# Expert weights copied to fixed places, one loop for pair and mixed steps, rings of 6, 3 and 3

## The chip, the cores and the metric

The kernel runs on one core of a Trainium2 chip. Its metric is the time of one execution on the device in microseconds, here the median of three runs. The engines are called as in the profile: PE is the matrix engine (PEld its weight loads), DVE the vector engine, ACT the scalar engine, POOL GpSimd, and SP the engine that only issues DMAs here.

## The reference, cut to what matters

The reference is one decoder layer over 32 sequences of 128 tokens with 128 features: a state space mixer, a cross attention over 77 context rows, and a mixture of 16 experts of which each token takes four. Each part is added to its input and normalized. The change lies in the experts alone:

```python
diff = x[:, :, None, :] - keys
logits = -jnp.sum(diff * diff, axis=-1) + jnp.einsum('bld,ed->ble', x, rw) + rb
topv, topi = jax.lax.top_k(logits, 4)
w = jax.nn.softmax(topv, axis=-1)
hidden = jax.nn.gelu(jnp.einsum('bld,efd->blef', x, w1) + b1, approximate=False)   # f = 512
exp_out = jnp.einsum('blef,edf->bled', hidden, w2) + b2
sel = jnp.take_along_axis(exp_out, topi[..., None], axis=2)
fused = jnp.sum(w[..., None] * sel, axis=2)
```

The kernel computes only the four chosen experts of each token.

## The kernel before, in words

Up to about 347 us the mixer, the attention and the routing run in groups of four sequences. Each token leaves four rows of 130 numbers in DRAM (`rows_dram`): its features as a high and a low 16-bit half, its weight and the place where its result belongs. Rows of one expert stand together. The weights of all 16 experts lie in SBUF as `w1_hi`, `w1_lo` and `w2_16`, in 16 bits.

Then the experts run in 72 steps of 256 rows. 64 of them are pair steps: all 256 rows belong to one expert. The last 8 are mixed steps: two single blocks of 128 rows, each with an expert of its own. Which rows and which expert a step takes is planned on the device: `step_row` holds the first row and `step_words` four expert numbers to a word. An engine reads these into registers (`read_plan`, `read_experts`) and computes addresses from them (`bass.ds(ex, 1)`).

One step j goes through the engines like this:

- SP loads its rows into `xg[j % 8]` (`load_rows` L448, `load_singles` L461). A buffer is free when the results of step j-8 have been scattered, so SP waits on `parts_sent` first.
- PE turns the rows (`turn`, four transposes, L1514), and DVE copies them out (`turned`, L1191).
- PE multiplies with w1 (`up`, for each of four 128-row parts of the hidden layer three matmuls through the helper `three`, L1291 to L1293). ACT applies gelu and makes the high half of the first two parts (`gelus`, L772 and L778; in mixed steps `gelus_mixed`, L788 and L795, twice as many of half the width). DVE makes the rest (`hid_first` and `hid_second`, L1197, L1200, L1205). The halves lie in `hid16[j % 4]`.
- PE multiplies with w2 (`down`, 24 matmuls L1555 to L1557, and two for the bias, L1559).
- DVE multiplies with the weights into `y_s[j % 4]` (`scaled`, L1214), after the scatter of step j-4 has landed.
- POOL scatters both halves to `parts_dram` (`send_parts`, two indirect DMAs, L609).

The order is written out by hand on each engine. PE's is turn(j), up(j-1), down(j-3); DVE's is turned(j), hid_first(j-2), scaled(j-3), hid_second(j-2). On PE, ACT and SP the first eight steps are peeled, then a loop runs seven times over eight steps, and the mixed steps follow as straight code in two parts of four (`mixed_steps`), each with its own reading of the plan. At the end PE does up(71) and down(69) to down(71).

After its last row load SP issues two loads of 1024 KB that bring back x2 (L473), then waits for all scatters, loads the parts, and the last sums and norms follow.

Of the kernel before, what the change touches and what calls it, by code (L numbers as in the profile page):

```python
# [27 lines left out]
F16 = mybir.dt.float16  # L28
# [8 lines left out]
P = 128  # L37
# [21 lines left out]
ROWS_RING, Y_RING, HID_RING = 8, 4, 4  # L59
# [16 lines left out]
def decoder_layer(nc, x, xT, ctxT, in_wT, conv_w, conv_b, norm_w, out_wT, dt_bias, a_log, d_param,  # L76
                  wq, bq, wk, bk, wv, bv, keysT, w1T, b1T, w2T, b2, rwT, rb, out):
    with ExitStack() as ctx:
# [173 lines left out]
        b2_lo = rows[1][0:1, :, :, :].rearrange("p t k w -> p (t k w)")[:, 0:E * D // 2].bitcast(F16)  # L252
        w_stage = [sb(f"w_stage{p}", [P, FF]) for p in range(2)]
# [121 lines left out]
        def _(sp):  # L375
# [99 lines left out]
            for q in range(Y_RING):  # L475
                sp.wait_ge(sem(f"parts_sent{q}"), 16 * HALVES * (STEPS // Y_RING))
# [10 lines left out]
        def _(pool):  # L487
# [116 lines left out]
            def send_parts(j, b):  # L604
                pool.wait_ge(sem("y_scaled"), j + 1)
                gate()
                for i in range(HALVES):
                    dst = xg[b][:, i, DST_COL:DST_COL + 1].bitcast(U32)
                    pool.indirect_dma_start(parts_dram, bass.IndirectOffsetOnAxis(ap=dst, axis=0),  # L609
                                            y_s[b % Y_RING][:, i, :], None, bounds_check=limit, oob_is_err=False  # L610
                                            ).then_inc(sem(f"parts_sent{b % Y_RING}"), 16)

            with pool.Fori(0, STEPS // ROWS_RING) as i:
                for b in range(ROWS_RING):
                    send_parts(ROWS_RING * i + b, b)
# [7 lines left out]
        def _(act):  # L623
# [142 lines left out]
            def gelus(j, b, ex):  # L766
                p = b % 2
                wait(act, "hid_low", 2 * (j - 1))
                for f in range(NF):
                    act.wait_ge(sem("up"), 2 * j + f // 2 + 1)  # L770
                    hb = banks[2 + 2 * p + f // 2]
                    act.activation(hid[p][:, f, :], hb[:, (f % 2) * STEP:(f % 2 + 1) * STEP], ACT.Gelu,  # L772
                                   bias=b1_s[:, bass.ds(ex, 1), f:f + 1].rearrange("p e f -> p (e f)"),
                                   scale=1.0 / W_SCALE).then_inc(sem("hidden"), 1)
                    if f == 1:
                        wait(act, "down", j - HID_RING + 1)
                        act.wait_ge(sem("hidden"), NF * j + 2)
                        act.activation(hid16[b % HID_RING][:, 0:2, 0, :], hid[p][:, 0:2, :], ACT.Copy  # L778
                                       ).then_inc(sem("hid_high"), 1)

            def gelus_mixed(j, b, ex):
                p = b % 2
                wait(act, "hid_low", 2 * (j - 1))
                for f in range(NF):
                    act.wait_ge(sem("up"), 2 * j + f // 2 + 1)
                    for n in range(HALVES):
                        at = (f % 2) * STEP + n * P
                        ins = act.activation(hid[p][:, f, n * P:(n + 1) * P], banks[2 + 2 * p + f // 2][:, at:at + P],  # L788
                                             ACT.Gelu, bias=b1_s[:, bass.ds(ex[n], 1), f:f + 1].rearrange(
                                                 "p e f -> p (e f)"), scale=1.0 / W_SCALE)  # L790
# [7 lines left out]
            def gelu_steps(first):  # L798
# [860 lines left out]
```

## Time and profile before

| | before |
|---|---|
| median of 3 runs | 663.45 us (662.25 to 665.22) |
| the profiled execution | 664.84 us |
| its span, first to last instruction | 663.1 us |
| mean granted clock of PE | 0.922 |
| PE busy | 547.8 us (83%), 4891 matmuls |
| DVE, ACT, POOL busy | 442.6, 344.1, 375.1 us |
| expert loop, first to last multiplication L1214 | 367.2 to 609.9 us |

Busy times are unions over an engine's instructions; a matmul's duration is longer than the distance to the next one, since they are pipelined. All times of day are microseconds from the span's start.

### The profile page before, as it was taken

The page shows a single profiled execution, that of the slowest core. Times are in us where ns is not written, and L with a number is a line of the kernel's source. Part 1 is how long each engine was busy: PE and PEld are TensorE (multiplying, and loading weights), DVE is VectorE, ACT ScalarE, POOL GpSimd, SP SyncE. Part 2 cuts the span into 40 slices and gives each one's busy share as a digit, 9 for nine tenths or more (in the row PEclk, how much of TensorE's full clock was granted, in tenths as well). Part 3 has the DMA queues.
Part 4 walks back from the last instruction along what each step waited for, and adds up shares of the span by engine and source line. Part 5 has one row for each costly group of instructions (what it writes and reads, how often), then busy time and mean ns, then how long its engine had stood idle before and what let it go on. Part 6 is the DMA issues. An engine that isn't in the chain of part 4 may idle for free. (4 is left out here: it accounts for less than half of the span.)

```text
span 663.1 us, 16684 instructions
## 1 busy us (share of the span) xinstructions
PE 547.8 (83%) x4891; PEld 464.2 (70%) x4892; DVE 442.6 (67%) x1192; ACT 344.1 (52%) x794; POOL 375.1 (57%) x414
## 2 busy tenths in 40 slices
PE   3999999899999999966303999999999999996641
PEld 3878888787878787754202898998988988774210
DVE  1754677686868686865581877877877877543465
ACT  0545566465656565643202766766766766551023
POOL 5133155868686868667772555655655656535122
PEclk9999999999999999985555999999999999999686
DMA  7022121314132322223195122222222222330872
GB/s 261 21 57 58 41 82 57 111 39 124 57 114 66 94 87 78 72 81 107 65 154 109 58 82 81 82 78 86 84 77 85 82 76 77 101 111 2 319 243 71
DMA packets 58044, 61.86 MB, mean 93 GB/s; under 512 B 13514, under 2 KB 44882, under 8 KB 56849
## 3 DMA queue, kind: packets, MB, share of 16 engines
q1 hardware_dynamic: 41538, 38.61, 20.3%
q0 software_dynamic: 8768, 17.07, 7.6%
q10 hardware_dynamic: 7696, 5.66, 3.2%
q8 instruction: 22, 0.36, 0.2%
q14 instruction: 20, 0.16, 0.1%
HBM read 37.92 MB, written 24.41 MB: 94 GB/s over the span
## 5 line engine op out<-in xcount | busy, mean ns | idle before, releaser
L609 POOL DMA_INDIRECT parts_dram<-arena x144 | 144.3, 1002 | 116.0 <-DVE arena L1214 71.5
L590 POOL DMA_INDIRECT rows_dram<-rows,pos x128 | 130.7, 1021 | 60.4 <-issue 35.3
L772 ACT ACTIVATE arena<-bank,b_s 128x256 f32<-128x256 f32 x256 | 105.8, 465 | 57.8 <-DVE arena L1205 44.6
L1555 PE MATMUL bank<-w,arena 128*128 x576 | 113.5, 221 | 1.8 <-DVE arena L1205 1.0
L1556 PE MATMUL bank<-w,arena 128*128 x576 | 112.8, 221 | 0.0
L1557 PE MATMUL bank<-w,arena 128*128 x576 | 111.8, 220 | 0.0
L1291 PE MATMUL bank<-arena,w_hi 128*128 128x256 f16 (+1 forms) x320 | 84.9, 267 | 1.8 <-issue 0.9
L1293 PE MATMUL bank<-arena,w_hi 128*128 128x256 f16 (+1 forms) x320 | 84.5, 266 | 0.0
L1292 PE MATMUL bank<-arena,w_lo 128*128 128x256 f16 (+1 forms) x320 | 84.4, 265 | 0.1
L1214 DVE TENSOR_TENSOR arena<-bank,arena 128x256 f32<-128x256 f32 x72 | 30.5, 424 | 71.7 <-PE bank L1557 71.7
L1555 PEld LDWEIGHTS bank<-w,arena 128*128 128x128 f16 x576 | 56.3, 98 | 9.2 <-issue 5.6
L1556 PEld LDWEIGHTS bank<-w,arena 128*128 128x128 f16 x576 | 56.2, 98 | 4.6
L1557 PEld LDWEIGHTS bank<-w,arena 128*128 128x128 f16 x576 | 56.6, 98 | 0.0
L1291 PE MATMUL bank<-x_lo,conv_hi 128*128 128x512 f32 x128 | 54.1, 423 | 0.8 <-ACT arena L656 0.8
L1514 PE MATMUL bank<-ident,arena 128*128 128x128 f16 x288 | 28.4, 222 | 31.7 <-DMA arena<-rows_dram 26.7
L1292 PE MATMUL bank<-x_hi,conv_lo 128*128 128x512 f32 x128 | 51.7, 404 | 0.0
L1293 PE MATMUL bank<-x_hi,conv_hi 128*128 128x512 f32 x128 | 51.4, 402 | 0.0
L1197 DVE TENSOR_TENSOR arena<-arena 128x512 f16<-128x512 f32 x72 | 49.0, 681 | 1.0 <-ACT arena L778 1.0
L1205 DVE TENSOR_TENSOR arena<-arena 128x512 f16<-128x512 f32 x72 | 49.0, 681 | 0.0
L653 ACT ACTIVATE arena<-bank,convb_half 128x512 f32<-128x512 f32 x32 | 22.0, 688 | 46.0 <-PE bank L1293 46.0
L1514 PEld LDWEIGHTS bank<-ident,arena 128*128 128x128 f16 x288 | 19.1, 99 | 33.7 <-DMA arena<-rows_dram 27.2
L778 ACT ACTIVATE arena<-arena 128x512 f16<-128x512 f32 x64 | 40.3, 630 | 2.3
(237 smaller groups left out, 1354.4 us busy)
## 6 DMA issues: line engine op xcount, KB each, us to landing
arena<-rows_dram SPq DMA_DIRECT2D x64, 130.0 KB, 2.3
arena<-parts_dram SPq DMA_DIRECT2D x8, 1024.0 KB, 7.2
w_stage<-in_w1T_dram SPq DMA_DIRECT2D x16, 256.0 KB, 4.1
w_stage<-in_w2T_dram SPq DMA_DIRECT2D x16, 256.0 KB, 2.9
parts_dram<-arena POOLq DMA_INDIRECT x144
arena<-in_xT_dram SPq DMA_DIRECT2D x4, 512.0 KB, 7.1
xT_g<-in_xT_dram SPq DMA_DIRECT2D x8, 256.0 KB, 3.8
arena<-in_x_dram SPq DMA_DIRECT2D x8, 256.0 KB, 3.3
```

The lines of the kernel that those rows point to most:

```text
L590: pool.indirect_dma_start(rows_dram, bass.IndirectOffsetOnAxis(ap=pos[p][:, n:n + 1], axis=0), rows[p][:, t, k, :], None).then_inc(sem(f"r ...
L609: pool.indirect_dma_start(parts_dram, bass.IndirectOffsetOnAxis(ap=dst, axis=0), y_s[b % Y_RING][:, i, :], None, bounds_check=limit, oob_i ...
L772: act.activation(hid[p][:, f, :], hb[:, (f % 2) * STEP:(f % 2 + 1) * STEP], ACT.Gelu, bias=b1_s[:, bass.ds(ex, 1), f:f + 1].rearrange("p e ...
L1197: v.tensor_tensor(h[:, 0:2, 1, :], wide[:, 0:2, :], h[:, 0:2, 0, :], ALU.subtract).then_inc(sem("hid_low"), 1)
L1205: v.tensor_tensor(h[:, 2:4, 1, :], wide[:, 2:4, :], h[:, 2:4, 0, :], ALU.subtract).then_inc(sem("hid_low"), 1)
L1291: mm(ps, lhi, rlo, start=start, stop=False)
L1292: mm(ps, llo, rhi, start=False, stop=False)
L1293: return mm(ps, lhi, rhi, start=False, stop=stop)
L1514: ins = nc.tensor.transpose(turn_ps[p][:, hl, i * P:(i + 1) * P], xg[b][:, i, hl * D // 2:(hl + 1) * D // 2].bitcast(F16), ident16[:, :])
L1555: mm(ps, h[:, f, 1, rows_of_i], w2[:, 0, :], start=(f == 0), stop=False)
L1556: mm(ps, h[:, f, 0, rows_of_i], w2[:, 1, :], start=False, stop=False)
L1557: ins = mm(ps, h[:, f, 0, rows_of_i], w2[:, 0, :], start=False, stop=(f == NF - 1))
```

## The change

The constants of the loop are now: four passes (`ITERS`) of 18 steps, 16 pair steps and 2 mixed steps, at places b = 8 and b = 17 of a pass. On PE, ACT and SP the first pass is peeled and the other three are a loop; POOL and DVE loop over passes too. Rings must divide 18: `xg` has 6 buffers instead of 8, `y_s` and `hid16` have 3 instead of 4.

The weights of an expert lie side by side in one tensor `w_all`, 4 KB in each partition. For a mixed step SP copies the two experts' weights, 512 KB each, from `w_all` to one of four fixed places `staged` (in the buffers `rows`, which are free by then). The copies are issued in SP's program behind the row load of b = 1 (for the step at 8) and of b = 9 (for the step at 17). PE's up and down of a mixed step read the fixed places; the bias b2 is still read by the expert's register. `gelus` handles both kinds. At the start of a pass PE reads the plan's words for the last pass (4 pairs, 4 singles) and for this one (16 pairs, 4 singles).

```diff
-ROWS_RING, Y_RING, HID_RING = 8, 4, 4
+ITERS = 4
+PAIRS_IT = PAIRS // ITERS
+SINGLES_IT = SINGLES // ITERS
+STEPS_IT = STEPS // ITERS
+MIXED_AT = (STEPS_IT // 2 - 1, STEPS_IT - 1)
+ROWS_RING, Y_RING, HID_RING = 6, 3, 3
...
-        w1_hi = sb("w1_hi", [P, E, NF, P], F16)
-        w1_lo = sb("w1_lo", [P, E, NF, P], F16)
-        w2_16 = sb("w2_16", [P, E, NF, 2, D], F16)
+        w_all = sb("w_all", [P, E, 4 * FF], F16)
...
+        def w_views(w):
+            lead = "p e" if len(w.shape) == 3 else "p"
+            cut = (lambda a, b: w[:, :, a:b]) if len(w.shape) == 3 else (lambda a, b: w[:, a:b])
+            return (cut(0, FF).rearrange(f"{lead} (f m) -> {lead} f m", m=P),
+                    cut(FF, 2 * FF).rearrange(f"{lead} (f m) -> {lead} f m", m=P),
+                    cut(2 * FF, 4 * FF).rearrange(f"{lead} (f a m) -> {lead} f a m", a=2, m=D))
+        w1_hi, w1_lo, w2_16 = w_views(w_all[:, :, :])
...
+        staged = [rows[n // 2][:, :, :, :].rearrange("p t k w -> p (t k w)")[:, n % 2 * 2 * FF:(n % 2 + 1) * 2 * FF].bitcast(F16)
+                  for n in range(SINGLES_IT)]
...
+        def kind_of(b):
+            if b in MIXED_AT:
+                return "mixed", HALVES * MIXED_AT.index(b)
+            return "pair", b - sum(m < b for m in MIXED_AT)
+        def rows_loaded(i, b):
+            loads = [16 * (HALVES if n in MIXED_AT else 1) for n in range(b % ROWS_RING, STEPS_IT, ROWS_RING)]
+            return sum(loads) * i + sum(loads[:b // ROWS_RING + 1])
+        def parts_landed(i, b):
+            return 16 * HALVES * (STEPS_IT // Y_RING * i + b // Y_RING + 1)
+        def back(i, b, n):
+            return (i, b - n) if b >= n else (i - 1, b - n + STEPS_IT)
...
-            def load_rows(first):
-                at = read_plan(step_row, first, ROWS_RING, SPE, E * REGION)
-                for b in range(ROWS_RING):
-                    if not isinstance(first, int):
-
-                        q, n = b % Y_RING, ROWS_RING // Y_RING * (i - 1) + b // Y_RING + 1
-                        sp.wait_ge(sem(f"parts_sent{q}"), 16 * HALVES * n)
-                    sp.dma_start(xg[b], rows_dram[bass.ds(at[b], STEP), :].rearrange("(i p) w -> p i w", p=P)
-                                 ).then_inc(sem(f"xg_loaded{b}"), 16)
+            def load_rows(i):
+                at = read_plan(step_row, PAIRS_IT * i, PAIRS_IT, SPE, E * REGION)
+                single_at = read_plan(step_row, PAIRS + SINGLES_IT * i, SINGLES_IT, SPE, E * REGION)
+                single_ex = read_experts(PAIRS // WORD + i, SINGLES_IT, SPE)
+                def stage(m):
+                    for n in (HALVES * m, HALVES * m + 1):
+                        sp.dma_start(staged[n], w_all[:, bass.ds(single_ex[n], 1), :].rearrange("p e w -> p (e w)")
+                                     ).then_inc(sem(f"w_staged{m}"), 16)
+                for b in range(STEPS_IT):
+                    if not isinstance(i, int) or b >= ROWS_RING:
+                        sp.wait_ge(sem(f"parts_sent{b % Y_RING}"), parts_landed(*back(i, b, ROWS_RING)))
+                    kind, n = kind_of(b)
+                    if kind == "pair":
+                        sp.dma_start(xg[b % ROWS_RING], rows_dram[bass.ds(at[n], STEP), :].rearrange(
+                            "(i p) w -> p i w", p=P)).then_inc(sem(f"xg_loaded{b % ROWS_RING}"), 16)
+                    else:
+                        for h in range(HALVES):
+                            sp.dma_start(xg[b % ROWS_RING][:, h, :], rows_dram[bass.ds(single_at[n + h], P), :]
+                                         ).then_inc(sem(f"xg_loaded{b % ROWS_RING}"), 16)
+                    if b in (1, STEPS_IT // 2):
+                        stage(0 if b == 1 else 1)
 
             load_rows(0)
-            with sp.Fori(1, PAIRS // ROWS_RING) as i:
-                load_rows(ROWS_RING * i)
-
-            def load_singles(b0):
-                at = read_plan(step_row, PAIRS + HALVES * b0, ROWS_RING, SPE, E * REGION)
-                for n in range(ROWS_RING):
-                    b, i = b0 + n // HALVES, n % HALVES
-                    if i == 0:
-                        sp.wait_ge(sem(f"parts_sent{b % Y_RING}"), 16 * HALVES * ((PAIRS - ROWS_RING + b) // Y_RING + 1))
-                    sp.dma_start(xg[b][:, i, :], rows_dram[bass.ds(at[n], P), :]).then_inc(sem(f"xg_loaded{b}"), 16)
-
-            for b0 in range(0, ROWS_RING, ROWS_RING // HALVES):
-                load_singles(b0)
+            with sp.Fori(1, ITERS) as i:
+                load_rows(i)
...
+            def scaled(i, b):
+                q, r = b % Y_RING, b % ROWS_RING
+                if not isinstance(i, int) or STEPS_IT * i + b >= Y_RING:
+                    dve.wait_ge(sem(f"parts_sent{q}"), parts_landed(*back(i, b, Y_RING)))
...
+            def weights_of(kind, n, ex, h):
+                if kind == "mixed":
+                    return w_views(staged[n + h])
+                e = bass.ds(ex[0], 1)
+                return (w1_hi[:, e, :, :].rearrange("p e f m -> p (e f) m"),
+                        w1_lo[:, e, :, :].rearrange("p e f m -> p (e f) m"),
+                        w2_16[:, e, :, :, :].rearrange("p e f a m -> p (e f) a m"))
+            def up(i, b, ex):
+                j, p = STEPS_IT * i + b, b % 2
+                kind, n = kind_of(b)
                 wait(pe, "xgT", j + 1)
+                if kind == "mixed":
+                    pe.wait_ge(sem(f"w_staged{n // HALVES}"), 16 * HALVES * (i + 1))
+                width = STEP // len(ex)
                 for f in range(NF):
                     wait(pe, "hidden", NF * (j - 2) + 2 * (f // 2) + 2)
...
+                    for h in range(len(ex)):
+                        wh, wl, _ = weights_of(kind, n, ex, h)
+                        at = (f % 2) * STEP + h * width
+                        cols = slice(h * width, (h + 1) * width)
+                        ins = three(banks[2 + 2 * p + f // 2][:, at:at + width], wh[:, f, :], wl[:, f, :],
+                                    xgT[p][:, 0, cols], xgT[p][:, 1, cols])
...
+            def read_iteration(i, n_pairs):
+                pair_ex = read_experts(PAIRS_IT // WORD * (i + 1) - n_pairs // WORD, n_pairs, PE)
+                return [None] * (PAIRS_IT - n_pairs) + pair_ex, read_experts(PAIRS // WORD + i, SINGLES_IT, PE)
+
             def steps(i):
...
                 peeled = isinstance(i, int)
...
+                if not peeled:
+                    last = read_iteration(i - 1, WORD)
+                now = read_iteration(i, PAIRS_IT)
+                for b in range(STEPS_IT):
+                    turn(i, b)
                     if not peeled or b >= 1:
...
+                        ib, bb = back(i, b, 1)
+                        up(ib, bb, experts_of(*(now if b >= 1 else last), bb))
                     if not peeled or b >= BACK:
...
+                        ib, bb = back(i, b, BACK)
+                        down(ib, bb, experts_of(*(now if b >= BACK else last), bb))
 
             steps(0)
...
+            with pe.Fori(1, ITERS) as i:
                 steps(i)
...
+            last = read_iteration(ITERS - 1, WORD)
+            up(ITERS - 1, STEPS_IT - 1, experts_of(*last, STEPS_IT - 1))
+            for b in range(STEPS_IT - BACK, STEPS_IT):
+                down(ITERS - 1, b, experts_of(*last, b))
```

`turn`, `down`, `gelus` and `send_parts` change in the same way: the step is counted as (pass i, place b), buffers are chosen by b modulo the new rings.

## Rows read from the trace of the kernel before

**Rows 1.** Windows, mid loop: length, busy us and count by engine, clock, DMA share, GB/s

```profile
450.00:500.00 50.00, 48.74 (x654) 44.71 (x652) 38.27 (x79) 33.98 (x79) 30.55 (x32) 1.00 0.29 84
```

**Rows 2.** Timeline of DVE, line L1214: start, length, [idle before <-releaser]

```profile
367.24 0.42 DVE L1214 TENSOR_TENSOR arena<-bank,arena 128x256 f32<-128x256 f32 x1 [0.20 <-PE bank L1557]
...
409.69 0.42 DVE L1214 TENSOR_TENSOR arena<-bank,arena 128x256 f32<-128x256 f32 x1 [2.24 <-PE bank L1557]
412.77 0.42 DVE L1214 TENSOR_TENSOR arena<-bank,arena 128x256 f32<-128x256 f32 x1 [0.64 <-PE bank L1557]
...
421.73 0.42 DVE L1214 TENSOR_TENSOR arena<-bank,arena 128x256 f32<-128x256 f32 x1 [0.54 <-PE bank L1557]
```

**Rows 3.** Timeline of POOL's scatters and of SP's row loads after them

```profile
412.19 0.98 POOL L609 DMA_INDIRECT parts_dram<-arena  x1 [0.30 <-issue]
...
414.61 0.37 SPq L448 DMA_DIRECT2D arena<-rows_dram  x1
...
417.61 0.37 SPq L448 DMA_DIRECT2D arena<-rows_dram  x1
```

**Rows 4.** Landing of L448's DMAs; DMA issues 350 to 612: count, KB, us to landing

```profile
DMA to landing us min/median/max: 2.1/2.3/3.7
...
arena<-rows_dram SPq DMA_DIRECT2D x16, 65.0 KB, 1.9
conv_hi<-x_dram SPq DMA_DIRECT2D x1, 1024.0 KB, 6.6
conv_lo<-x_dram SPq DMA_DIRECT2D x1, 1024.0 KB, 8.8
```

**Rows 5.** Timeline of PE, the turns L1514

```profile
405.55 0.40 PE L1514 MATMUL bank<-ident,arena 128*128 128x128 f16 x4 [0.66 <-issue]
...
409.41 0.39 PE L1514 MATMUL bank<-ident,arena 128*128 128x128 f16 x4
...
415.49 0.39 PE L1514 MATMUL bank<-ident,arena 128*128 128x128 f16 x4
418.47 0.39 PE L1514 MATMUL bank<-ident,arena 128*128 128x128 f16 x4
421.45 0.39 PE L1514 MATMUL bank<-ident,arena 128*128 128x128 f16 x4
...
576.10 0.38 PE L1514 MATMUL bank<-ident,arena 128*128 128x128 f16 x4 [1.05 <-issue]
```

**Rows 6.** Timeline of DVE, line L1214, T(60) to T(71) in part

```profile
558.55 0.42 DVE L1214 TENSOR_TENSOR arena<-bank,arena 128x256 f32<-128x256 f32 x1 [0.69 <-PE bank L1557]
...
575.15 0.42 DVE L1214 TENSOR_TENSOR arena<-bank,arena 128x256 f32<-128x256 f32 x1 [1.88 <-PE bank L1557]
581.98 0.42 DVE L1214 TENSOR_TENSOR arena<-bank,arena 128x256 f32<-128x256 f32 x1 [4.01 <-PE bank L1557]
...
597.50 0.42 DVE L1214 TENSOR_TENSOR arena<-bank,arena 128x256 f32<-128x256 f32 x1 [2.63 <-PE bank L1557]
603.43 0.42 DVE L1214 TENSOR_TENSOR arena<-bank,arena 128x256 f32<-128x256 f32 x1 [3.97 <-PE bank L1557]
606.82 0.42 DVE L1214 TENSOR_TENSOR arena<-bank,arena 128x256 f32<-128x256 f32 x1 [1.43 <-PE bank L1557]
609.92 0.42 DVE L1214 TENSOR_TENSOR arena<-bank,arena 128x256 f32<-128x256 f32 x1 [2.08 <-PE bank L1557]
```

**Rows 7.** Timeline of PE in a mixed step's up: three matmuls of one part

```profile
587.96 0.23 PE L1291 MATMUL bank<-arena,w_hi 128*128 128x128 f16 x1
588.07 0.22 PE L1292 MATMUL bank<-arena,w_lo 128*128 128x128 f16 x1
588.13 0.22 PE L1293 MATMUL bank<-arena,w_hi 128*128 128x128 f16 x1
```

**Rows 8.** Windows in the mixed steps, columns as in rows 1

```profile
575.00:576.00 1.00, 0.05 (x1) 0.00 (x0) 0.84 (x2) 0.00 (x0) 0.00 (x0) 1.00 0.01 0
...
577.00:580.00 3.00, 2.90 (x28) 2.90 (x29) 0.97 (x3) 1.34 (x5) 1.52 (x2) 0.51 0.73 194
```

More of the change, by code:

```diff
@@ L770, in gelus @@
                     act.wait_ge(sem("up"), 2 * j + f // 2 + 1)
[L771 to L790, printed above, removed]
+                    for n, e in enumerate(ex):
+                        width = STEP // len(ex)
+                        at = (f % 2) * STEP + n * width
+                        ins = act.activation(hid[p][:, f, n * width:(n + 1) * width],
+                                             banks[2 + 2 * p + f // 2][:, at:at + width], ACT.Gelu,
+                                             bias=b1_s[:, bass.ds(e, 1), f:f + 1].rearrange("p e f -> p (e f)"),
+                                             scale=1.0 / W_SCALE)
                     ins.then_inc(sem("hidden"), 1)
@@ L796, in gelus_mixed, with gelu_steps @@
                                        ).then_inc(sem("hid_high"), 1)
-            def gelu_steps(first):
-                ex = read_experts(first, ROWS_RING, ACTE)
-                for b in range(ROWS_RING):
-                    gelus(first * WORD + b, b, ex[b])
+            def gelu_steps(i):
+                pair_ex = read_experts(PAIRS_IT // WORD * i, PAIRS_IT, ACTE)
+                single_ex = read_experts(PAIRS // WORD + i, SINGLES_IT, ACTE)
+                for b in range(STEPS_IT):
+                    kind, n = kind_of(b)
+                    gelus(i, b, pair_ex[n:n + 1] if kind == "pair" else single_ex[n:n + HALVES])
             pad_experts(act, ACTE, E // 2)
@@ L805, in _ @@
             gelu_steps(0)
[L806 to L811 removed]
+            with act.Fori(1, ITERS) as i:
+                gelu_steps(i)
             def norm_out(f, p):
@@ L1227, in _, with step @@
-            for j in range(ROWS_RING):
-                step(j, j)
-            with dve.Fori(1, STEPS // ROWS_RING) as i:
-                for b in range(ROWS_RING):
-                    step(ROWS_RING * i + b, b)
-            for j in (STEPS, STEPS + 1, STEPS + 2):
-                if j < STEPS + 2:
-                    hid_first(j - 2, (j - 2) % ROWS_RING)
-                scaled(j - 3, (j - 3) % ROWS_RING)
-                if j < STEPS + 2:
-                    hid_second(j - 2, (j - 2) % ROWS_RING)
+            def step(i, b):
+                j = STEPS_IT * i + b
+                whole = not isinstance(i, int)
+                if whole or j < STEPS:
+                    turned(j, b % 2)
+                if whole or 2 <= j < STEPS + 2:
+                    hid_first(j - 2, (b - 2) % STEPS_IT)
+                if whole or j >= 3:
+                    scaled(*back(i, b, 3))
+                if whole or 2 <= j < STEPS + 2:
+                    hid_second(j - 2, (b - 2) % STEPS_IT)
@@ L1240, in sum_parts @@
+            for b in range(STEPS_IT):
+                step(0, b)
+            with dve.Fori(1, ITERS) as i:
+                for b in range(STEPS_IT):
+                    step(i, b)
+            for b in range(3):
+                step(ITERS, b)
             def sum_parts(f, p):
@@ L1527, in up @@
                     if f % 2:
                         ins.then_inc(sem("up"), 1)
-            def up_mixed(j, p, ex):
-                wait(pe, "xgT", j + 1)
-                for f in range(NF):
-                    wait(pe, "hidden", NF * (j - 2) + 2 * (f // 2) + 2)
-                    for n in range(HALVES):
-                        at = (f % 2) * STEP + n * P
-                        half = slice(n * P, (n + 1) * P)
-                        wh = w1_hi[:, bass.ds(ex[n], 1), f, :].rearrange("p e m -> p (e m)")
-                        wl = w1_lo[:, bass.ds(ex[n], 1), f, :].rearrange("p e m -> p (e m)")
-                        ins = three(banks[2 + 2 * p + f // 2][:, at:at + P], wh, wl,
-                                    xgT[p][:, 0, half], xgT[p][:, 1, half])
-                    if f % 2:
-                        ins.then_inc(sem("up"), 1)
@@ L1544, in down @@
-            def down(j, b, ex):
-                wait(pe, "y_scaled", j - 1)
-                h = hid16[b % HID_RING]
-                for i in range(HALVES):
-                    ex_i = ex[i] if isinstance(ex, tuple) else ex
-                    rows_of_i = slice(i * P, (i + 1) * P)
-                    ps = banks[6 + b % 2][:, i * D:(i + 1) * D]
+            def down(i, b, ex):
+                j = STEPS_IT * i + b
+                kind, n = kind_of(b)
+                wait(pe, "y_scaled", j - 1)
+                hd = hid16[b % HID_RING]
+                for h in range(HALVES):
+                    _, _, w2 = weights_of(kind, n, ex, h)
+                    rows_of_h = slice(h * P, (h + 1) * P)
+                    ps = banks[6 + b % 2][:, h * D:(h + 1) * D]
@@ L1563, in _, with experts_of @@
             BACK = 3
+            def experts_of(pair_ex, single_ex, b):
+                kind, n = kind_of(b)
+                return pair_ex[n:n + 1] if kind == "pair" else single_ex[n:n + HALVES]
+            def read_iteration(i, n_pairs):
+                pair_ex = read_experts(PAIRS_IT // WORD * (i + 1) - n_pairs // WORD, n_pairs, PE)
+                return [None] * (PAIRS_IT - n_pairs) + pair_ex, read_experts(PAIRS // WORD + i, SINGLES_IT, PE)
             def steps(i):
                 peeled = isinstance(i, int)
-                back = 0 if peeled else WORD
```

107 lines of the change are left out of this document (25 added, 82 removed).

## Prediction

> **What bounds the kernel now.** I read the windows first, then the timeline of one step on every engine, then DMA issues and landings. In the middle of the expert loop the matrix engine (PE) is the bound: 48.74 of 50 us busy at clock 1.00 [rows 1]. A step's end is taken as the start of DVE's multiplication L1214, T(j) for step j. PE's program goes turn(j), up(j-1), down(j-3), so the turn at 409.41, just before T(13) = 409.69, is turn(17) [rows 2, 5]; turn(20) at 418.47 to turn(21) at 421.45 is the dense step, 2.98 to 2.99 us [rows 5].
>
> What the change touches is the circle that refills a row buffer. T(13) = 409.69; POOL's second scatter begins at 412.19 and runs 0.98 [rows 2, 3]; SP, which waits for that scatter to land, issues the next load into the same buffer at 414.61, 4.92 after T(13). For T(14) it is 417.61 - 412.77 = 4.84 [rows 2, 3]. I take 4.9. The load lands 2.3 later (2.1 to 3.7) [rows 4]. With eight buffers the load that T(13) releases is that of step 21: it lands near 416.9 and turn(21) begins at 421.45 [rows 5], so it is 4.5 us early. That lead hides the whole circle today.
>
> Two other places cost PE time. At the loop's return (every 8 steps) PE stands 0.66 us, and the step after takes 409.41 - 405.55 = 3.86 in place of 2.99 [rows 5]: 0.87 more, so 1.5 to 1.6 for each return. And the mixed steps at the end are slow: T(60) to T(64) is 16.60 us for four steps, T(64) to T(68) another 22.35 [rows 6], where eight dense steps are 23.9. In a mixed step a matmul with a newly computed weight address comes 0.10 to 0.12 after the one before it, one without comes 0.06 after [rows 7]: PE's sequencer, not the array, is late.
>
> **The change part by part.**
>
> *Fixed weights.* A mixed step has 24 matmuls of 128 columns where a pair step has 12 of 256, the same columns. Without computed addresses it should run at the array's pace, 2.99. Gain if nothing else binds: 16.60 + 22.35 - 23.9 = 15.1 us. The drain after T(68) is 5.93 + 3.39 + 3.10 = 12.42 [rows 6]; it holds one mixed up and three mixed downs, and by the spacings in [rows 7] I take 4.1 + 2.8 + 2.5 = 9.4. Gain 3.0 (bounds 0 and 5).
>
> *Fewer returns.* Seven become three, four times 1.6: 6.4 us gained, if nothing else binds.
>
> *Rings of 6.* This I hold to decide. The load that T(j) releases is now that of step j+6. T(13) would release step 19, landing at 414.61 + 2.3 = 416.9, while turn(19) stands at 415.49 [rows 3, 5]: 1.4 us late, where eight buffers were 4.5 early (two dense steps, 5.97, are the difference). PE is in order, so down(j+3), which sits behind turn(j+6), is late too, and its T releases the load of step j+9. The circle closes over three steps: 4.9 (T to issue) + 2.3 (landing) + 3.26 (turn(20) at 418.47 to T(17) at 421.73 [rows 2, 5]) = 10.46, or 3.49 a step in place of 2.99. With the shortest values (4.84, 2.1, 3.24) it is 3.39; no row gives 2.99.
>
> *Rings of 3.* y: DVE's T(j) needs the scatter of j-3, which has landed 4.9 after T(j-3), and three dense steps are 9.0: 4.1 us of cover, cost 0. hid16: ACT's copy of step j needs down(j-3), which PE runs before up(j): cost 0.
>
> *Sum of these.* T(0) stays at 367.24. T(5) is five dense steps on (14.9), since the first six loads wait for nothing. Then 63 steps to T(68) at 3.49 (219.9), then 9.4 of drain: 367.24 + 14.9 + 219.9 + 9.4 = 611.4, against 609.92 now [rows 6]. So the loss by the ring (63 x 0.505 = 31.8) about eats up all gains, before what follows.
>
> *Copies.* Eight times SP issues two copies of 512 KB between the row loads of b=1 and 2, or 9 and 10. SBUF to SBUF copies of this size don't appear in the trace. The nearest rows are two loads of 1024 KB, issued 0.4 us apart, which landed after 6.6 and 8.8 us [rows 4]: 2 MB in 9.2 us, so 1 MB holds the engines some 3 to 5 us. The row load behind it is issued one step later. Bounds for its delay: 0.4 (only the tail of the copy is ahead of it) to 3. I take 1.3. Copies fall on two of three interleaved circles in turn, and a circle that was hit leaves room for the next, so I count half: 7 x 1.3 x 0.5 = 4.5 (bounds 1 and 17). The Trainium skill, in DMA: Bandwidth & Descriptors, section Queues, rings and completion order, says that each DMA engine goes round-robin between queues by packet; section Issuing engines are not separate DMA queues says that all issuers share the 16 engines. By that the copy also slows POOL's scatters, from which the next load starts, and speaks against counting copies as free: by it 7 x 1.3 in full, 9.1. While the 1024 KB loads ran, no row load waited for a scatter any more, so the trace can't decide.
>
> *PE's lead.* In the dense loop PE's sequencer works ahead, which hides the address arithmetic. After a wait at the turn it may have no lead. The nearest row is the step after a return, 0.87 longer [rows 5]; the other bound is 0, if only the first matmul waits and the sequencer goes on. Per circle of three steps I take 0.3, nearer to 0 since the step after a return also begins on cold code: 21 x 0.3 = 6.3 (bounds 0 and 18). The Trainium skill's TensorE: Matmul & The Clock Gate, section Architectural detail: the array is 16× 32×32, not 1× 128×128, gives the engine a queue of 64; if waiting matmuls sit there, this term is 0 and the sum is 677. No row here shows a turn that waits in the middle of the loop.
>
> *The returns that stay.* Today's return reads the plan once, 0.66 us; where the tail's code reads it twice, PE stood 1.05 [rows 5]. A return now reads it four times (pairs and singles, of the last pass and of this one), so some 1.8 us; the wait for the rows hides 0.5 of it, and the first step behind it is longer by about 0.6: 3 x 1.9 = 5.7 (bounds 2 and 8).
>
> *Smaller ones.* Mixed steps load in two DMAs, the second issued later and landing after 1.9 [rows 4]: 1 in all. At the start loads 2 to 5 queue behind the first copies: PE has the first two turns and an up to do meanwhile, so 1. POOL has 2.3 us of work a step and stays below 3.49. SP's read of 20 plan words falls into its wait. w_all holds the same bytes in another order: 0 before the loop. The two 1024 KB loads are issued after the last row load, as now.
>
> Total: T(71) = 611.4 + 4.5 + 6.3 + 5.7 + 1 + 1 = 629.9, 20.0 later than 609.92. What follows T(71) is untouched (53 us to the span's end). The profiled execution took 664.84 with a span of 663.1, the median is 663.45; the difference of 20 is laid on the median: **683 us**.
>
> **Rivals.**
>
> 1. *The ring does not bind* (faster). If the load of step j+6 were there in time, the gains stand alone: 15.1 + 6.4 + 3.0 = 24.5 less, 639 us. It decides as soon as the circle is under 9.0 us. For it: the PE bound of [rows 1] and slow mixed steps that really go away. Against it: 4.9 + 2.3 + 3.26 are all measured, and 1.4 us are missing.
>
> 2. *Ring at its floor, the rest hidden* (no change). Circle 10.2 to 10.46, the copies and the returns vanish in the 0.5 us of wait that each step has: T(71) between 606 and 613, so 660 to 667 us.
>
> 3. *The clock falls* (slower still). At a copy PE would stand 0.5 + 1.3 us. Today, after PE was busy for 0.05 of the us from 575 on, the granted clock was 0.51 in 577 to 580 [rows 8], its half level, and the step that holds this took 6.83 [rows 6]. Three us at half clock lose 1.5 us of PE's work; seven times 1.5: 10.5 more, 694 us. Against it: gaps of 0.66 at returns left the clock at 1.00.
>
> 4. *The change doesn't do what it says*: mixed steps still slow (b2's address is still computed twice a step). Then up to 15 us of gain are lost only where a mixed step is over 3.49; 8 x (4.15 - 3.49) = 5 more, 688 us, inside the range.
>
> **How the numbers follow.** Forecast (668 to 703, rival 4 included) 0.61; rival 3 0.15; rival 2 0.10; rival 1 0.10; beyond, 0.04. The range 660 to 707 leaves out rival 1 and the far part of rival 3. About 0.5% (3.3 us) is what can be told from no change here. Faster: rival 1 and the low end of rival 2 (0.03), 0.13; same: the rest of rival 2 and the low end of the forecast (0.02), 0.09; slower: 0.78.
>
> **What would show it.** Right: PE idle at L1514 in nearly every step, ended by the DMA arena<-rows_dram; T spaced 3.4 to 3.7 us, in the peeled pass from step 6 on, no longer 2.99; each row load issued 4.9 us after a T; wider gaps at the loads behind the copies; mixed steps no longer than pair steps. PE's matmul and DVE's work unchanged in count and duration. Wrong: T still spaced 2.99 in the middle, or SP's load of step j+6 issued well under 4.9 us after T(j); or a loop whose time sits in half-clock stretches.

## The result, and the profile after

The changed kernel takes 714.33 us (711.5 to 719.36), the kernel before beside it 662.85: ratio 1.078 [1.075, 1.082]. Forecast were 683 us, range 660 to 707: the direction and the ring as its cause came, but the loss is 51 us where 20 were forecast, 31 us more. (Ratios leave disturbed executions out, so one can differ a little from the quotient of the medians.) The profiled execution took 711.5 with a span of 709.6.

The window that answers to [rows 1], and what PE waited for at the turns (line, releaser: us, times, longest):

```profile
450.00:500.00 50.00, 39.20 (x487) 33.44 (x488) 27.70 (x58) 24.79 (x59) 24.03 (x24) 0.96 0.34 104
```

```profile
PE bank L1535 <- DMA arena<-rows_dram: 57.5, 28, 27.9
...
PE bank L1535 <- issue: 12.3, 3, 5.5
```

PE is busy 39.2 of 50 us where it was 48.74. The turns are now L1535; 27.9 of the 57.5 us is the one wait at the loop's start, 26.7 before, so 29.6 are new: PE waits for row loads in the middle of the loop. T is now L1238. These are T(0), T(3) and T(5), T(7) and T(8), T(19) to T(22), T(23) and T(24), T(32) and T(33), T(50) and T(51), T(68) and T(71), answering to [rows 2] and [rows 6]:

```profile
366.86 0.42 DVE L1238 TENSOR_TENSOR arena<-bank,arena 128x256 f32<-128x256 f32 x1 [0.38 <-PE bank L1581]
...
377.67 0.42 DVE L1238 TENSOR_TENSOR arena<-bank,arena 128x256 f32<-128x256 f32 x1 [1.87 <-PE bank L1581]
...
384.61 0.42 DVE L1238 TENSOR_TENSOR arena<-bank,arena 128x256 f32<-128x256 f32 x1 [1.36 <-PE bank L1581]
...
394.26 0.42 DVE L1238 TENSOR_TENSOR arena<-bank,arena 128x256 f32<-128x256 f32 x1 [1.83 <-PE bank L1581]
397.24 0.42 DVE L1238 TENSOR_TENSOR arena<-bank,arena 128x256 f32<-128x256 f32 x1 [0.53 <-PE bank L1581]
...
442.89 0.42 DVE L1238 TENSOR_TENSOR arena<-bank,arena 128x256 f32<-128x256 f32 x1 [2.17 <-PE bank L1581]
446.03 0.42 DVE L1238 TENSOR_TENSOR arena<-bank,arena 128x256 f32<-128x256 f32 x1 [0.69 <-PE bank L1581]
449.24 0.42 DVE L1238 TENSOR_TENSOR arena<-bank,arena 128x256 f32<-128x256 f32 x1 [0.76 <-PE bank L1581]
454.17 0.42 DVE L1238 TENSOR_TENSOR arena<-bank,arena 128x256 f32<-128x256 f32 x1 [2.11 <-PE bank L1581]
457.90 0.42 DVE L1238 TENSOR_TENSOR arena<-bank,arena 128x256 f32<-128x256 f32 x1 [1.28 <-PE bank L1581]
460.91 0.43 DVE L1238 TENSOR_TENSOR arena<-bank,arena 128x256 f32<-128x256 f32 x1 [0.57 <-PE bank L1581]
...
493.30 0.42 DVE L1238 TENSOR_TENSOR arena<-bank,arena 128x256 f32<-128x256 f32 x1 [0.76 <-PE bank L1581]
503.70 0.42 DVE L1238 TENSOR_TENSOR arena<-bank,arena 128x256 f32<-128x256 f32 x1 [2.87 <-PE bank L1581]
...
569.71 0.42 DVE L1238 TENSOR_TENSOR arena<-bank,arena 128x256 f32<-128x256 f32 x1 [0.71 <-PE bank L1581]
581.01 0.42 DVE L1238 TENSOR_TENSOR arena<-bank,arena 128x256 f32<-128x256 f32 x1 [3.88 <-PE bank L1581]
...
647.31 0.42 DVE L1238 TENSOR_TENSOR arena<-bank,arena 128x256 f32<-128x256 f32 x1 [0.76 <-PE bank L1581]
...
655.81 0.42 DVE L1238 TENSOR_TENSOR arena<-bank,arena 128x256 f32<-128x256 f32 x1 [1.40 <-PE bank L1581]
```

T(71) lies at 655.81, 45.9 later than in [rows 6], and that is nearly all of the 46.5 that the span grew. The pattern of a ring that binds is plain: two steps of 3.1 to 3.2, then one of 4.9 (449.24 to 454.17). It begins at T(3), 10.81 after T(0), and not after T(5) as the sum had it. A mixed step by itself runs at the pace of a pair step, as forecast: PE does down(8) between T(7) and T(8), 2.98 us, and up(26) between T(23) and T(24), 3.01. And there are two holes of 10.40 and 11.30 us, T(33) and T(51), that nothing before resembles.

The load of step 25 on SP; then PE's turn(6), the first whose load waits for a scatter, turn(25), and the two turns in the holes:

```profile
447.80 0.37 SPq L491 DMA_DIRECT2D arena<-rows_dram  x1
```

```profile
374.00 0.40 PE L1535 MATMUL bank<-ident,arena 128*128 128x128 f16 x4 [1.21 <-DMA arena<-rows_dram]
...
450.16 0.40 PE L1535 MATMUL bank<-ident,arena 128*128 128x128 f16 x4 [1.03 <-DMA arena<-rows_dram]
...
498.73 0.60 PE L1535 MATMUL bank<-ident,arena 128*128 128x128 f16 x4 [5.54 <-issue]
...
575.03 0.60 PE L1535 MATMUL bank<-ident,arena 128*128 128x128 f16 x4 [5.43 <-issue]
```

One turn of the circle: T(19) 442.89 to the load 447.80 is 4.91, to turn(25) 450.16 is 2.36, to T(22) 454.17 is 4.01: 11.28 us, where the prediction had 4.9 + 2.3 + 3.26 and 0.3 of lead. The first two parts are as forecast, the third is 0.75 longer.

The holes are the back edges of PE's loop (turns 36 and 54): PE waits for nothing that the profile shows. The DMA queues point to the cause (queue, kind: packets, MB, share): first the changed kernel over the whole second pass, 423 to 499, then the kernel before in 400 to 560, the middle of its loop.

```profile
q1 hardware_dynamic: 5899, 5.12, 22.8%
q0 software_dynamic: 1216, 2.22, 9.2%
q8 instruction: 10, 0.16, 0.9%
q14 instruction: 4, 0.03, 0.1%
```

```profile
q1 hardware_dynamic: 13376, 6.53, 16.9%
q0 software_dynamic: 3165, 6.28, 10.1%
q14 instruction: 1, 0.01, 0.0%
```

The old loop of 8 steps has no packet on q8 in 160 us. The new one of 18 fetches ten packets of 16 KB in one pass, three of them in the 9 us of the return (490.5, 493.4, 496.7). So its code does not stay resident: each pass fetches it again. That PE stands at the back edge until it is there is tested in e5. Behind the standstill the granted clock is low as well (columns as in [rows 1]; 0.50 is the 1.2 GHz level), so the first step is slow:

```profile
496.00:499.00 3.00, 0.27 (x3) 0.28 (x4) 0.00 (x0) 0.00 (x0) 0.79 (x1) 0.50 0.77 256
499.00:502.00 3.00, 3.00 (x31) 2.98 (x29) 1.36 (x3) 1.12 (x4) 0.00 (x0) 0.50 0.66 231
```

### The profile page after: what moved, and what is told of

Its sections match the earlier page's. It is cut to its first block and busy times, and to the rows that moved or that the text cites. A ratio compares the mean times of both kernels' runs of the same rounds, so it can differ in the third digit from the quotient of the medians.

```text
span 709.6 us, 16406 instructions
## 1 busy us (share of the span) xinstructions
PE 552.8 (78%) x4891; PEld 462.3 (65%) x4892; DVE 442.2 (62%) x1192; ACT 344.7 (49%) x794; POOL 372.8 (53%) x414
## 5 line engine op out<-in xcount | busy, mean ns | idle before, releaser
L813 ACT ACTIVATE arena<-bank,b_s 128x256 f32<-128x256 f32 (+1 forms) x320 | 124.4, 446 | 123.6 <-PE bank L1316 43.3
L1579 PE MATMUL bank<-w_all,arena 128*128 x512 | 104.5, 223 | 0.9 <-DVE arena L1229 0.9
L1580 PE MATMUL bank<-w_all,arena 128*128 x512 | 102.6, 223 | 0.0
L1581 PE MATMUL bank<-w_all,arena 128*128 x512 | 101.5, 221 | 0.1
L1238 DVE TENSOR_TENSOR arena<-bank,arena 128x256 f32<-128x256 f32 x72 | 30.6, 425 | 93.2 <-PE bank L1581 93.2
L1535 PE MATMUL bank<-ident,arena 128*128 128x128 f16 x288 | 29.4, 228 | 69.7 <-DMA arena<-rows_dram 57.5
L1314 PE MATMUL bank<-arena,w_all 128*128 128x256 f16 x256 | 71.3, 279 | 3.3 <-issue 1.8
L1315 PE MATMUL bank<-arena,w_all 128*128 128x256 f16 x256 | 71.4, 279 | 0.0
L1316 PE MATMUL bank<-arena,w_all 128*128 128x256 f16 x256 | 71.1, 278 | 0.0
L1535 PEld LDWEIGHTS bank<-ident,arena 128*128 128x128 f16 x288 | 18.6, 101 | 75.7 <-DMA arena<-rows_dram 62.8
L1215 DVE COPY arena<-bank 128x512 f16<-128x512 f16 x72 | 30.3, 420 | 42.6 <-PE bank L1535 42.3
L1579 PEld LDWEIGHTS bank<-w_all,arena 128*128 128x128 f16 x512 | 50.5, 99 | 6.8 <-issue 1.4
L1580 PEld LDWEIGHTS bank<-w_all,arena 128*128 128x128 f16 x512 | 50.4, 98 | 5.7 <-issue 0.2
L1581 PEld LDWEIGHTS bank<-w_all,arena 128*128 128x128 f16 x512 | 50.8, 99 | 0.2 <-issue 0.2
L821 ACT ACTIVATE arena<-arena 128x512 f16<-128x512 f32 x72 | 45.4, 630 | 3.2
```

Of the source, the lines that this page charges most:

```text
L813: ins = act.activation(hid[p][:, f, n * width:(n + 1) * width], banks[2 + 2 * p + f // 2][:, at:at + width], ACT.Gelu, bias=b1_s[:, bass.d ...
L1314: mm(ps, lhi, rlo, start=start, stop=False)
L1315: mm(ps, llo, rhi, start=False, stop=False)
L1316: return mm(ps, lhi, rhi, start=False, stop=stop)
L1535: ins = nc.tensor.transpose(turn_ps[p][:, hl, h * P:(h + 1) * P], xg[b % ROWS_RING][:, h, hl * D // 2:(hl + 1) * D // 2].bitcast(F16), ide ...
L1579: mm(ps, hd[:, f, 1, rows_of_h], w2[:, f, 0, :], start=(f == 0), stop=False)
```

## The experiments

"Step" is the mean distance of T from T(12) to T(57), returns included; 3.21 us in the kernel before, 4.28 in the changed one. In all runs the kernel before took 662.9 to 664.6.

| run | us | ratio to before, 95% | step us |
|---|---|---|---|
| changed | 714.3 | 1.078 [1.075, 1.082] | 4.28 |
| e1 nine row buffers | 655.7 | 0.988 [0.982, 0.995] | 3.48 |
| e2 copies of 64 columns | 712.9 | 1.075 [1.067, 1.083] | 4.16 |
| e3 PE's passes written out | 704.6 | 1.061 [1.054, 1.068] | 4.04 |
| e4 kernel before, wait of j-6 | 704.4 | 1.061 [1.054, 1.068] | 3.79 |
| e5 nine buffers, PE written out | 638.8 | 0.962 [0.959, 0.965] | 3.06 |
| e6 no copies in passes 2 to 4 | 708.8 | 1.067 [1.061, 1.073] | 4.15 |
| e7 PE at fixed addresses | 712.3 | 1.072 [1.068, 1.076] | 4.14 |
| e8 e4, PE at fixed addresses | 685.5 | 1.034 [1.029, 1.038] | 3.51 |
| e9 e4, PE's loop written out | 701.9 | 1.058 [1.052, 1.065] | 3.79 |
| e10 e3, e6 and e7 in one | 695.6 | 1.038 [1.032, 1.045] | 3.71 |

**e1: a deeper ring.**

```diff
-ROWS_RING, Y_RING, HID_RING = 6, 3, 3
+ROWS_RING, Y_RING, HID_RING = 9, 3, 3
```

(The three new buffers count their loads on semaphores of the setup, from 16 on.)

> The changed kernel with nine row buffers in place of six (three staging and three hidden buffers stay). Theory ring: the circle of T(j-6), its scatter, load j, its landing, turn j and T(j-3) took 11.1 to 13.1 us per three steps in the changed kernel; with nine buffers the same circle covers six steps, under 2.2 us a step, so nothing waits for it and a step falls to its 2.98 us of matmuls. T(71) at 366.9 + 71 x 2.98 + about 12 for the two returns = 590 to 595 in place of 655.8, so 645 to 655 us, below the kernel before. Theory code fetch and copies: the loads are late because other packets hold the DMA engines, and a deeper ring wins little: 695 us or more.

655.69 us, T(71) at 601.45, no wait for row loads inside the loop: 0.7 us above the ring theory's forecast and far from 695. The ring is the main cause, and the rest of the change is worth having: the kernel is 1.2% [0.5, 1.8] faster than before. Steps in the looped passes are about 3.1, and the two holes are still there (11.25 and 10.10).

**e2: less copy traffic.**

```diff
-   sp.dma_start(staged[n], w_all[:, bass.ds(single_ex[n], 1), :]...
+   cols = 4 * FF if isinstance(i, int) else 64
+   sp.dma_start(staged[n][:, 0:cols], w_all[:, bass.ds(single_ex[n], 1), 0:cols]...
```

> The changed kernel with the copies of the weights cut to 64 of 2048 columns in passes 2 to 4 (12 of the 16 copies; the mixed steps then compute with the weights of the first pass). Theory copies: they hold the queue and the DMA engines, 2 to 3 us for each of six pairs, and each stalls a circle by that much: 694 to 702 us. Theory ring and returns: a pair of copies takes 2.7 to 3 us of the engines and falls into a circle with rest elsewhere only once in nine steps: 706 to 714 us, at most 5 us less than the changed kernel.

712.88, not told apart from the changed kernel: by the ratios the bytes of 12 copies cost 2.3 us, give or take 6. (The mixed steps of passes 2 to 4 then compute with weights of the first pass, here and in e6.)

**e3: PE's loop written out.**

```diff
-    peeled = isinstance(i, int)
+    peeled = isinstance(i, int) and i == 0
...
-with pe.Fori(1, ITERS) as i:
+for i in range(1, ITERS):
     steps(i)
```

> The changed kernel with TensorE's four passes written out, no loop on TensorE alone; the other engines keep theirs. Theory return: TensorE's two back edges cost it 5.4 and 5.5 us (turns at 498.7 and 575.0), where falling through cost 1.3, so 8 to 9 us go: 702 to 706 us. Theory ring alone: at the return the ring had starved TensorE anyway (loads and scatters late from the other engines' returns), so the time stays within 3 us of the changed kernel, 710 to 714 us.

704.57: 1.7 points of ratio, some 11 us, give or take 5, go, as the return theory had it. Not all of it need be the returns: in the steps that waited, turn to T(j-3) is 3.71 in the median, 4.00 in the changed kernel.

**e4: the shorter ring alone, in the old kernel.** Eight buffers stay; only the wait is moved.

```diff
 for b in range(ROWS_RING):
-    if not isinstance(first, int):
-        q, n = b % Y_RING, ROWS_RING // Y_RING * (i - 1) + b // Y_RING + 1
-        sp.wait_ge(sem(f"parts_sent{q}"), 16 * HALVES * n)
+    if not isinstance(first, int) or b >= 6:
+        q, n = (b + 2) % Y_RING, (b + 2) // Y_RING
+        m = 0 if isinstance(first, int) else ROWS_RING // Y_RING * i
+        sp.wait_ge(sem(f"parts_sent{q}"), 16 * HALVES * (m + n - 1))
```

(The loads of the singles wait for the scatter of step j-6 in the same way.)

> The kernel before, its eight buffers kept, with one thing changed: load j waits for the scatter of step j-6 in place of j-8. No copies, loop of eight steps. Theory ring: the 58 dense steps go from 2.98 us to a third of a circle of 10.5 to 10.8 us, 3.5 to 3.6, so +30 to +36 us; the mixed steps at 4.5 us hide it: 690 to 699 us. If the circle is 11.9 us here too, +57: 718 to 722 us. Theory code fetch and copies: without the long loop and the copies six buffers cost little, under 672 us.

704.35: 41 us for the ring alone, 5 more than the most I gave the short circle, and less than the long one. The circle through T(45), load 51, turn(51) and T(48), on DVE, SP and PE:

```profile
538.20 0.42 DVE L1214 TENSOR_TENSOR arena<-bank,arena 128x256 f32<-128x256 f32 x1 [2.14 <-PE bank L1557]
...
549.35 0.42 DVE L1214 TENSOR_TENSOR arena<-bank,arena 128x256 f32<-128x256 f32 x1 [2.03 <-PE bank L1557]
```

```profile
543.09 0.37 SPq L448 DMA_DIRECT2D arena<-rows_dram  x1
```

```profile
545.43 0.40 PE L1514 MATMUL bank<-ident,arena 128*128 128x128 f16 x4 [0.90 <-DMA arena<-rows_dram]
```

4.89 + 2.34 + 3.92. Again only the last part is longer than forecast, here with the old code, no copies and no instruction fetch (q8 is silent from 406 to 599 us). The long loop and the copies are not needed for it.

**e5: both cures in one** (the edits of e1 and e3).

> Nine row buffers and TensorE's passes written out, together. With nine buffers alone (655.7 us) T(33) and T(51), the first that follow a return of TensorE's loop, still come 11.25 and 10.10 us after the T ahead of them. Theory return (TensorE refetches its 18 steps at each back edge): both fall to about 3.1, -15 us, less what the written-out code adds: 639 to 644 us. Theory that the gap is a return of DVE, POOL or SP, or that the written-out code is fetched late as well: 652 us or more.

638.83 us, 3.8% [3.5, 4.1] faster than the kernel before: the best version found. The return's hole, T(32) and T(33), in e1 and then here; then turn(36) in e1 and here:

```profile
466.23 0.42 DVE L1242 TENSOR_TENSOR arena<-bank,arena 128x256 f32<-128x256 f32 x1 [0.86 <-PE bank L1585]
477.48 0.43 DVE L1242 TENSOR_TENSOR arena<-bank,arena 128x256 f32<-128x256 f32 x1 [3.88 <-PE bank L1585]
```

```profile
468.30 0.42 DVE L1242 TENSOR_TENSOR arena<-bank,arena 128x256 f32<-128x256 f32 x1 [0.54 <-PE bank L1585]
472.83 0.42 DVE L1242 TENSOR_TENSOR arena<-bank,arena 128x256 f32<-128x256 f32 x1 [1.33 <-PE bank L1585]
```

```profile
471.50 0.60 PE L1539 MATMUL bank<-ident,arena 128*128 128x128 f16 x4 [5.38 <-issue]
```

```profile
469.62 0.38 PE L1539 MATMUL bank<-ident,arena 128*128 128x128 f16 x4 [1.43 <-issue]
```

11.25 becomes 4.53. The other engines' loops were left as they are, so the hole is PE's. Written out, PE fetches its code too, but in a straight line; with the same reads of the plan it stands 1.43 at turn(36) and 0.47 at turn(54), so the reads are not the hole either. How much the old kernel would gain by PE's loop written out alone was not run; e9 against e4 has 2 us, not told apart from nothing. In this kernel PE is busy again as in [rows 1], now with the mixed steps among the others:

```profile
450.00:500.00 50.00, 48.57 (x709) 46.47 (x706) 39.44 (x81) 36.33 (x88) 32.28 (x33) 1.00 0.43 127
```

**e6: no copies at all in passes 2 to 4**, so without their issue on SP either.

```diff
-   if b in (1, STEPS_IT // 2):
+   if isinstance(i, int) and b in (1, STEPS_IT // 2):
        stage(0 if b == 1 else 1)
...
-   pe.wait_ge(sem(f"w_staged{n // HALVES}"), 16 * HALVES * (i + 1))
+   pe.wait_ge(sem(f"w_staged{n // HALVES}"), 16 * HALVES)
```

> The changed kernel (six buffers) without any of the 12 weight copies of passes 2 to 4, so without their issue on SyncE either; their mixed steps compute with the weights of the first pass. With the copies cut to 64 columns it stayed at 712.9 us, so their traffic costs nothing. Theory issue: the loads behind a pair of copies (steps 2 and 10 of a pass) left 6.0 to 7.0 us after their T in place of 4.9, so six pairs x 1.0 to 1.5 us = 6 to 9 us go: 703 to 708 us. Theory ring without copies: the wait moves to another step of the circle, under 4 us: 710 to 714 us.

708.80: 1.15 points of ratio, 7.6 us with some 4.5 either way. The issue theory's range is 703 to 708, the other's begins at 710: nearer to the first, not settled.

**e7: no computed addresses on PE, in the changed kernel.** In the steps of one expert, expert 0's weights are used in place of the planned expert's (and its bias b2 in all steps).

```diff
-   e = bass.ds(ex[0], 1)
+   e = slice(0, 1)
...
-   ... b2_16[:, bass.ds(ex[h % len(ex)], 1), :] ...
+   ... b2_16[:, 0:1, :] ...
```

> The changed kernel (six buffers) with TensorE's weights in the steps of one expert read at fixed addresses (expert 0, the output is then of expert 0's weights); loop, ring, waits and copies stay. Theory lead (the sequencer works out addresses and falls behind after each wait): turn to T(j-3) in the steps that waited goes from 4.04 to 3.3 us, 0.7 x some 20 circles = 14 us; with less code per pass the returns shrink too, up to 15 us: 685 to 700 us. Theory that the longer turn to T(j-3) is due to DVE or ACT being late: 708 us or more.

712.25: a miss for the lead theory as I had put it. Turn to T(j-3) did fall, to 3.27 in the median of the steps that waited, but the time came back as longer waits. The loads left 5.48 us after their T on the mean (5.33 in the changed kernel), and behind some waits of 2 us and more PE ran slowly (columns as in [rows 1]):

```profile
490.00:493.00 3.00, 2.07 (x15) 1.63 (x16) 1.41 (x4) 0.59 (x2) 1.96 (x2) 0.78 0.41 109
493.00:496.00 3.00, 3.00 (x34) 2.92 (x33) 0.16 (x1) 1.60 (x4) 0.00 (x0) 0.65 0.16 39
...
566.00:569.00 3.00, 3.00 (x29) 2.79 (x27) 1.33 (x3) 2.19 (x5) 0.99 (x1) 0.63 0.35 88
```

There turn to T took 4.9 in place of 3.27, and a later T releases a later load. So the prediction's rival 3 came, at returns and at late loads. That the lower clock took the gain back is argued and not shown, so I tried the same edit where less else is in the way.

**e8: the same edit on e4.**

```diff
-   wh = w1_hi[:, bass.ds(ex, 1), f, :].rearrange("p e m -> p (e m)")
-   wl = w1_lo[:, bass.ds(ex, 1), f, :].rearrange("p e m -> p (e m)")
+   wh = w1_hi[:, 0:1, f, :].rearrange("p e m -> p (e m)")
+   wl = w1_lo[:, 0:1, f, :].rearrange("p e m -> p (e m)")
```

(Likewise w2 and b2 in the steps of one expert; mixed steps are as before.)

> The kernel before with load j waiting for the scatter of step j-6 (704.35 us as it was), now with TensorE's weights of the steps of one expert at fixed addresses (expert 0). In that run the circle was 4.90 + 2.35 + 3.98 = 11.3 us for three steps, where the prediction had 4.9 + 2.3 + 3.26 and 0.3. Theory lead: the last part falls to 3.3, the circle to 10.5 or 10.6, so 0.7 to 0.8 us x 19 circles = 13 to 15 us: 689 to 692 us. Theory DVE or ACT: no change, 702 to 706 us.

685.49, a little below the forecast: 2.75 points of ratio, 18 us, give or take 5, less than e4. The same circle as shown for e4, T(45), load 51, turn(51), T(48):

```profile
528.77 0.42 DVE L1214 TENSOR_TENSOR arena<-bank,arena 128x256 f32<-128x256 f32 x1 [1.38 <-PE bank L1557]
...
539.25 0.42 DVE L1214 TENSOR_TENSOR arena<-bank,arena 128x256 f32<-128x256 f32 x1 [1.38 <-PE bank L1557]
```

```profile
533.66 0.37 SPq L448 DMA_DIRECT2D arena<-rows_dram  x1
```

```profile
535.99 0.40 PE L1514 MATMUL bank<-ident,arena 128*128 128x128 f16 x4 [1.24 <-DMA arena<-rows_dram]
```

4.89 + 2.33 + 3.26 = 10.48, and the step from T(12) to T(57) is 3.51: the prediction's bare circle, 10.46 and 3.49. What made it longer in e4 is PE's address arithmetic after a wait, and neither DVE nor ACT. The first matmul with weights behind turn(51) shows part of it, in e4 and then here: 0.52 us after the turn's start and 0.23.

```profile
545.95 0.28 PE L1291 MATMUL bank<-arena,w_hi 128*128 128x256 f16 x1
```

```profile
536.22 0.27 PE L1291 MATMUL bank<-arena,w_hi 128*128 128x256 f16 x1
```

In the changed kernel the same edit shortened the same part (e7), without a gain in time.

**e9: is it the fetching that delays the loads?** (e4, with e3's edit on the old loop of eight steps.)

> The kernel before with load j waiting for the scatter of step j-6 (704.35 us), TensorE's loop of eight steps written out. The loop of eight left no instruction packet between 399 and 599 us; written out it fetches its code all through, some 16 KB every 8 us, as the changed kernel does. Theory fetch delays the scatters: T to load goes from 4.98 us to 5.2 to 5.4, so 0.2 to 0.4 us x 19 circles = 4 to 8 us slower: 708 to 712 us. Theory that the late scatters of the changed kernel come from its copies and its pairs of half loads alone: no change, 702 to 706 us (the loop's returns cost 0.7 us each before).

701.89, no slower than e4, with 42 packets on q8 in place of 22 (so q8 is PE's queue). The time alone does not price the fetch, since written-out code also shortens turn to T(j-3) after a wait, 3.67 in the median for 3.92, and ends the returns. T to load does: 4.91 in the median, 4.90 in e4 (means 5.13 and 4.99). A delay by straight-line fetching is not seen in it.

**e10: the three suspects away at once** (the edits of e3, e6 and e7).

> The changed kernel (six buffers) with the three suspects of its extra time taken away at once: TensorE's passes written out, its weights in the steps of one expert at fixed addresses (expert 0), no copies in passes 2 to 4. Theory that the ring's circle is as the prediction's first terms had it (4.9 + 2.3 + 3.26, T(71) = 611.4) and that lead, copies and returns together make the rest: T(71) at 611 to 625 and 666 to 680 us. Theory that something else holds the loads (or that the clock falls in the longer waits, as it did in the changed kernel with fixed addresses alone, 712.25 us): 690 us or more.

695.6 (687.8 to 699.6), by the ratio some 690: above the range of 666 to 680, T(71) at 633.66 in the execution of 687.76. The windows show where (columns as in [rows 1]):

```profile
375.00:400.00 25.00, 19.70 (x261) 18.50 (x259) 14.62 (x30) 13.59 (x35) 12.69 (x13) 0.93 0.37 114
...
476.00:565.00 89.00, 77.91 (x1085) 71.50 (x1083) 60.76 (x125) 56.78 (x138) 49.97 (x51) 1.00 0.27 74
...
595.00:634.00 39.00, 30.99 (x401) 27.73 (x397) 22.62 (x46) 19.07 (x47) 20.01 (x20) 0.91 0.35 107
```

In the stretch at full clock 25 steps, T(28) 476.42 to T(53) 565.62, take 3.57 each, close to the bare circle. Before and after it the clock is at 0.91 to 0.96, and single steps take 6.8 to 7.6. Of the turns there, 9, 26, 65 and 71 had waited 1.9 to 3.0 us, and then turn to T(j-3) took 4.7 to 4.9 at a clock of 0.65 to 0.69, where 3.27 is usual; turns 6, 20, 23 and 60 had waited as long, and the clock stayed at 1.00. The loads of steps 20, 26, 60 and 62 had left 6.4 to 6.9 after their T. So the three suspects explain the calm stretch. What makes single loads late stays open, and so does why the clock fell behind some waits and not behind others. PE's shorter work alone does not bring it: e8 has it too, in a ring that binds, and its clock was 1.00:

```profile
460.00:570.00 110.00, 96.95 (x1312) 88.77 (x1310) 75.80 (x157) 68.75 (x157) 62.29 (x63) 1.00 0.26 74
```

## Why the prediction was wrong

**Right.** The ring of six binds, PE waits at L1535 for row loads, T to load is 4.9 and the landing 2.3 where nothing disturbs, the bare circle is 10.5 (e8), fixed weights bring the mixed steps to the pace of a pair step (2.98 and 3.01), the drain is 655.81 - 647.31 = 8.5 (forecast 9.4), y and hid16 rings of 3 cost nothing that shows: with them e5 runs at 3.06. Rival 1 is refuted by the waits, rival 2 by T(71). e1 shows that rival 1's condition, a ring that does not bind, was worth 59 us by the medians.

**Wrong: "Per circle of three steps I take 0.3."** This term, PE's lead, was mis-sized. e4 and e8 differ only in PE's addresses: (3.79 - 3.51) x 3 = 0.84 per circle, by 21 circles 17.7 us, where I had 6.3 and a bound of 18. (In the changed kernel itself the term can't be taken out alone, as e7 shows.) I chose the value nearer to 0 because I held the step after a return, 0.87, to be slowed by cold code. It was the better measure: the old loop fetched nothing there. The Trainium skill's TensorE: Matmul & The Clock Gate, section Architectural detail: the array is 16× 32×32, not 1× 128×128, with its queue of 64, would have made this term 0; the runs decide against that use of it: the matmuls behind a waiting turn did not all stand ready (0.52 and 0.23 us above).

**Wrong: the returns, "3 x 1.9 = 5.7".** I priced the reads of the plan and not the length of the body. The holes at T(33) and T(51) are 10.40 and 11.30 where a mean step is some 4.0: 13.7 us for two. e3 takes back some 11 by the ratios, part of it by a shorter turn to T; e1 to e5 about 17, of which 14 are T(15), T(33) and T(51) and the rest is that the looped steps took 3.1. Nothing in the trace of before could price it, but that its q8 queue was silent in the loop and busy elsewhere was a row to be read.

**Wrong: "T(5) is five dense steps on (14.9), since the first six loads wait for nothing."** turn(6) needs the first load that waits for a scatter, and it stands ahead of down(3), and so of T(3), in PE's program. By the prediction's own circle T(5) is 5.97 + 10.46 = 16.4 after T(0); it came 17.75 after it, and with nine buffers (e1) 15.00.

**Not settled: the copies**, 4.5; without them 7.6, give or take 4.5. The 9.1 that the prediction set beside the Trainium skill's DMA: Bandwidth & Descriptors, section Queues, rings and completion order, is as compatible. Its reason, the copies' traffic, is not shown: the bytes cost 2.3 us, give or take 6 (e2).

**Sum by T(71).** 611.4 - 0.9 (drain) + 17.7 + 13.7 + 7.6 + 2 (smaller terms, not tested) = 651.5; measured 655.8, forecast 629.9. Of the remaining 4.3, T(5) has 2.5 (384.61 for 382.1), of which the smaller terms hold up to 1. The rest, and the fact that the effects don't add up (e7, e10), go with the clock and with loads that leave late: T to load, the first load of each step from 6 on, is 5.33 on the mean in the changed kernel, 5.24 without copies, 4.99 in e4. What causes that delay stays open; a straight fetch of code is not seen to (e9).

**Rival 3, the clock**, was priced for the copies. It came at the returns (0.50 in 496 to 502), where it is part of the 13.7, and once behind a wait of 1.79 us at turn(16) (0.65 from there to T(13)); over 380 to 655 the mean clock is 0.97.

## What to carry to other kernels

Before shortening a ring, close its circle in the trace, event to event, and price the engine's restart after each wait at the slowest restart that the trace shows, not near zero. When a loop's body grows, look at the instruction queue inside the loop: if it is silent now, a longer body may still have to be fetched anew in each pass. And when a change of several parts is slower, undo one part at a time: here the kernel came out some 25 us faster than before, once the ring was nine deep and PE's loop written out.

## What the runs showed of the hardware

A PE loop of 18 steps was fetched again in each pass, ten packets of 16 KB, with 5.4 to 5.5 us of standstill at each back edge; one of 8 steps stayed resident, with no packet in 160 us and 0.5 to 0.7 us at each return.

Code that ran straight on showed no standstill of that size: 1.43 us at most in e5, 0.73 in e3, reads of the plan included. With computed weight addresses PE needed 3.92 us from a turn that had waited to T in e4, with fixed ones 3.27 (e8, medians), and without a wait computed addresses cost nothing that shows (3.26 in the prediction's dense step). Taking this work from PE in a ring that binds gained 18 us at a clock of 1.00 (e8 against e4) and nothing that can be told in e7, where stretches behind waits of some 2 us ran at 0.63 to 0.65.
